# Feed-forward steady turn: one first-layer piece in each gap between a net's layers, and the next gelus behind its third and fourth layer

**Trace summary.** The page is one execution under the profiler, slowest core; times in us unless marked ns, Lnnn a source line. Parts: engine busy times, 40 slices in busy tenths (PEclk is TensorE's granted clock), DMA queues, the critical chain, the costliest instruction groups (busy, mean ns, idle before and its releaser), DMA issues.

```text
span 1654.4 us, 22200 instructions; the slowest of 8 cores (1646.3 to 1654.4 us)
## 1 busy us (share of the span) xinstructions
PE 1330.9 (80%) x7814; PEld 595.7 (36%) x7814; DVE 861.2 (52%) x1035; ACT 1009.5 (61%) x1551; POOL 13.4 (1%) x28
## 2 busy tenths in 40 slices
PE   4656888854499999999999999998897958888841
PEld 2324555533134333222222222222222525555531
DVE  4765788877543431233323223225545547887785
ACT  4544656553222212499999999988896535656641
POOL 1000000010000000000000000000000000000000
PEclk8877999986699999999999999999999979999975
DMA  9300111254300000200200010020005100211112
GB/s 225 93 4 23 52 52 52 92 113 101 78 1 1 1 1 0 103 1 1 95 8 1 1 52 1 1 102 1 1 1 134 52 26 14 89 52 52 52 51 77
DMA packets 12010, 76.78 MB, mean 46 GB/s; under 512 B 1639, under 2 KB 1639, under 8 KB 3584
## 3 DMA queue, kind: packets, MB, share of 16 engines
q1 hardware_dynamic: 8784, 62.94, 11.5%
q0 software_dynamic: 3120, 12.43, 4.6%
HBM read 62.62 MB, written 25.17 MB: 53 GB/s over the span
## 4 chain that ended last, share of the span: by engine, by line
PE 56%; DVE 15%; DVEq 11%; ACT 9%; issue 6%; DMA 2%; ACTq 1%; POOL 0%; SPq 0%; POOLq 0%
PE PS L1040 16%; PE PS L1018 11%; PE PS L811 7%; PE PS L382 4%; PE PS L825 4%; PE PS L404 3%; PE PS L971 3%; DVEq L647 2%; DVEq L640 2%; DVE f1zb L641 2%; ACT f2h L509 2%; ACT PT L1064 1%; DVE f2zb L641 1%; ACT f1h L509 1%; DMA x<-x1d 1%
## 5 line engine op out<-in xcount | busy, mean ns | idle before, releaser
L1064 ACT ACTIVATE PT<-PS,biasP 128x1024 bf16<-128x1024 f32 x512 | 520.1, 1154 | 51.0 <-PE PS L1018 50.5
L1018 PE MATMUL PS<-Q,K 64*128 64x512 bf16 x1024 | 203.0, 386 | 37.9 <-ACT PT L1064 14.2
L1040 PE MATMUL PS<-PT,vals 128*64 128x512 bf16 x1024 | 210.7, 408 | 0.5 <-ACT PT L1064 0.4
L1040 PE MATMUL PS<-PT,ones_c 128*64 128x512 bf16 x1024 | 198.7, 385 | 0.0
L1018 PEld LDWEIGHTS PS<-Q,K 64*128 64x128 bf16 x1024 | 60.8, 93 | 267.7 <-issue 267.7
L1090 DVE RECIPROCAL rec<-PS 128x512 f32<-128x512 f32 x32 | 107.4, 3356 | 90.3 <-PE PS L1040 90.3
L982 DVE SCALAR_TENSOR_TENSOR x<-PS,pk,x 128x256 f32<-128x256 f32 x64 | 27.9, 479 | 216.9 <-PE PS L971 216.3
L404 PE MATMUL PS<-f2h,wcn 128*128 128x256 bf16 x768 | 99.8, 295 | 49.6 <-ACT f2h L509 49.6
L382 PE MATMUL PS<-f1xj,wcn 128*128 128x512 bf16 x512 | 129.0, 402 | 11.0 <-DVE f1xj L564 8.2
L404 PE MATMUL PS<-f1h,wcn 128*128 128x256 bf16 x768 | 101.3, 297 | 42.3 <-ACT f1h L509 42.3
L382 PE MATMUL PS<-f2xj,wcn 128*128 128x512 bf16 x512 | 127.6, 400 | 0.1
(11 more groups left out here) (199 smaller groups left out, 1690.7 us busy)
## 6 DMA issues: line engine op xcount, KB each, us to landing
x<-xs SPq DMA_DIRECT2D x8, 1024.0 KB, 28.2
f1xin<-xs SPq DMA_DIRECT2D x8, 1024.0 KB, 6.5
x1d<-x SPq DMA_DIRECT2D x8, 1024.0 KB, 8.6
x<-x1d SPq DMA_DIRECT2D x8, 1024.0 KB, 9.8
x2d<-x SPq DMA_DIRECT2D x8, 1024.0 KB, 9.8
f2xin<-x2d SPq DMA_DIRECT2D x8, 1024.0 KB, 6.5
y<-x SPq DMA_DIRECT2D x8, 1024.0 KB, 8.7
wpf<-Wpj SPq DMA_DIRECT2D x4, 1024.0 KB, 10.6
```

Of the source, the lines that this page charges most:

```text
L1018: mm = pe.matmul(PS[0:128, s0 + 512 * h:s0 + 512 * h + QBL], KB[kt // 4][64 * h:64 * h + 64, ko:ko + 128], QB[qb][64 * h:64 * h + 64, p * ...
L1040: mm = pe.matmul(PS[64 * h:64 * h + 64, o:o + QBL], vals[:, v:v + 64] if i == 0 else ones_c[:], PT[(gs - 2) % 4][:, h * QBL:(h + 1) * QBL] ...
L1064: act.activation(PT[gs % 4][:], PS[0:128, s0:s0 + 1024], AF.Exp, bias=biasP[:, p:p + 1], scale=0.125).then_inc(sem("t_exp"), 1)
```

**Timings so far.**

| what | value |
|---|---|
| median of 3 runs | 1655.51 us (1655.2 to 1656.71) |
| profiled execution, its own time | 1656.02 us |
| its span, slowest core (core 2) | 1654.4 us |
| PE, ScalarE (ACT), VectorE (DVE) busy over the span | 80%, 61%, 52% |
| PE, DVE, ACT busy in 1460 to 1490 us (f2, steady) | 27.81, 26.41, 15.85 of 30 us |
| granted PE clock there, share of full | 0.90 |

**Reference program.**

```python
def _coupling_net(h):                 # widths 1024 -> 1024 -> 512 -> 256 -> 1
    h = gelu(h @ w1 + b1)
    h = gelu(h @ w2 + b2)
    h = gelu(h @ w3 + b3)
    return sigmoid(h @ w4 + b4)
def _twist(x):
    o_r, o_i, p_r, p_i = split(x, 4, axis=-1)
    return concatenate([p_r, -p_i, -o_r, o_i], axis=-1)

out = x
for _ in range(3):                    # three cycles
    combined = 0.7 * gf + 0.3 * _coupling_net(out)   # gf: one number per sequence
    coupling = 0.1 + adaptive_range * (combined - 0.5) * 2.0
    out = out + coupling * _twist(out)

x = x + 0.5 * ffn(layernorm(x))
x = x + attn(layernorm(x))
x = x + 0.5 * ffn(layernorm(x))
```

**Modification.** In the lists of TensorE and ScalarE, the piece that stood between the nets (t-2, cycle 1) and (t-1, cycle 0) is taken out of there, the later pieces each move up one place, and the net (t-2, cycle 2), which had one piece between its layers, gets two: one between l2 and l3, one between l3 and l4. On ScalarE the gelus of the next z, `("g", t - 1, 1, ...)`, which stood ahead of that net and right behind its l2, now stand behind its l3 and its l4; the same holds in the last turn (t = 8), which has no pieces. VectorE's list, the matmuls, the gelus and their counts are the same.

```diff
@@ tensor_order @@
     for t in range(3, NSL):
-        yield from uv(t, 0) + net(t - 2, 1, uv(t, 1, 2)) + uv(t, 3)
-        yield from net(t - 1, 0, uv(t, 4, 5)) + uv(t, 6) + net(t - 2, 2, uv(t, 7))
+        yield from uv(t, 0) + net(t - 2, 1, uv(t, 1, 2)) + net(t - 1, 0, uv(t, 3, 4))
+        yield from uv(t, 5) + net(t - 2, 2, uv(t, 6, 7))
@@ scalar_order @@
-        yield from uv(t, 0) + net(t - 2, 1, uv(t, 1, 2)) + uv(t, 3)
+        yield from uv(t, 0) + net(t - 2, 1, uv(t, 1, 2))
         if early:
             yield "n2sq", 0
-        yield from net(t - 1, 0, uv(t, 4, 5), after_l3=[("g", t - 2, 2, 0)], after_l4=[("g", t - 2, 2, 1)])
+        yield from net(t - 1, 0, uv(t, 3, 4), after_l3=[("g", t - 2, 2, 0)], after_l4=[("g", t - 2, 2, 1)])
         if early:
             yield from [("n2m2", 0), ("n2sq", 1)]
-        yield from uv(t, 6) + [("g", t - 1, 1, 0)]
-        yield from net(t - 2, 2, uv(t, 7), after_l2=[("g", t - 1, 1, 1)])
+        yield from uv(t, 5)
+        yield from net(t - 2, 2, uv(t, 6, 7), after_l3=[("g", t - 1, 1, 0)], after_l4=[("g", t - 1, 1, 1)])
```

**Estimate beforehand.** It took a ring through all three engines, 36.03 us a turn, as the bound; 1.55 us a turn won (15.5 us), less about 1 us per feed-forward in the last turn, gave -13.5 us: 1642 us, range 1631 to 1659.

**Outcome.** New time over old: 1.0072, so slower.

The changed kernel takes 1668.86 us (median); against the kernel before the ratio is 1.0072, with a 95% interval of 1.0058 to 1.0085: slower by 0.7%, where 1642 us was forecast. One of its four executions, with 1722.8 us, ran in a slow state in which one half of the chip's cores gets a lower clock; it is in the median and not in the ratio. The profiled execution took 1666.04 us, with a span of 1664.5 us.

A forecast was written before the change was run, and what follows sets the result against it.

The forecast's parts named there:

- the ring: Steady turn: third-cycle net, its tanh, `out`, the next slice's z, then the next net bound a turn through three engines, 36.03 us.
- The net shrinks from 10.33 to 9.53 us: Third-cycle net, first matmul to tanh: takes the form of net (t-1, cycle 0), 0.8 us less a turn.
- 0.75 us more goes between z and the net: Between z's end and layer 2, 2.73 us: pieces moved up bring the tanh ahead forward, about 0.75 us should go.
- This holds in five turns of each feed-forward: Steady turns: 1.55 us won a turn, five turns in each of two feed-forwards, 15.5 us.
- the last turn costs about 1 us in each: Last turn, without pieces: four gelus ahead of the tanh that releases `out`, about 1 us later in each feed-forward.
- The likeliest case leaves the clock alone: Whole kernel: the sum of -13.5 us, with no term for the clock; faster by over 0.2% given 0.67.
- the strongest way to the other side: Third-cycle layer 2: clock falls, 5.15 us instead of 3.65, some 2.5 us on the ring, about 1667 us; slower given 0.20.

**Why the prediction was wrong.**

The main cause: the change gathers most of TensorE's idle time of a turn into one stretch, of up to 4.8 us, ahead of the layer 2 of the third-cycle net (t-2, cycle 2); TensorE's clock falls there, and the layer 2 that then runs mostly at 1.2 GHz lies on the ring that sets a turn's length. It took over 4.5 us, in place of 3.65, in 66 of 80 steady turns (5 turns, 2 feed-forwards, 8 cores; 16 of 80 before). Those 66 turns took 35.8 to 37.8 us from one slice's output to the next, the other 14 took 34.5 to 34.9. With 18 useless matmuls put into that idle stretch no layer 2 there was slow; the kernel went from 1.0072 to 0.9942 of the time before, and the time from the first to the last slice's output, both feed-forwards together, from 510.6 to 492.3 us. Eight such matmuls at the same place in the kernel before changed nothing (0.9991, interval 0.9976 to 1.0006).

The kernel before had its slow stretch too, but elsewhere: behind the wait ahead of layer 4, in the next piece (3.62 us in place of 1.89) and the layer 2 of the net (t-2, cycle 1) (4.68 us), with a granted clock of 0.65. TensorE had the lower clock for 24 us of turns 3 to 7 in each feed-forward, 3.4 us of it in third-cycle layer 2s; after the change for 33 and 29 us, 23 and 17 us of it there. What the slow stretch cost at its old place was not tested by itself.

The steps of the prediction:

- *A turn is a ring: third-cycle net, tanh, `out`, the next z, its gelus, the next net.* Right for the changed kernel. For the kernel before it was incomplete. There four gelus of the next z stood ahead of layer 2's gelus in ScalarE's list, and these waited for VectorE: in a turn whose layer 2 started at 1486.70, ScalarE idled 2.55 us until half of that z was ready, and took layer 2's first gelu only at 1491.46.

```profile
1489.85 1.71 ACT L509 ACTIVATE f2h<-f2zb,pk 128x256 bf16<-128x256 f32 x4 [2.55 <-DVE f2zb L644]
...
1491.46 1.53 ACT L516 ACTIVATE f2h2b<-PS,pk 128x256 bf16<-128x256 f32 x4
```

So that layer 2 had time to spare, and its clock didn't matter: with layer 2 at 5.32 us, or at 3.65 us behind eight useless matmuls, turn 3 took 35.9 us. The change took this spare time away.

- *The net shrinks from 10.33 to 9.53 us, and 0.75 us more goes between z and the net, because the pieces move up: 1.55 us a turn, 36.03 to about 34.5 us.* Right as a sum wherever the clock held: with 18 filling matmuls the turns take 34.5 us (35.3 in turn 7 of the first feed-forward), with 9.52 us for the net and 2.05 us from z's end to layer 2. The split owed something to luck. The rows read were of turn 5, with 2.7 us from z to layer 2 and 10.3 us for the net; in turns 4 and 6 of the kernel before these were 2.1 us and 11.1 to 11.2 us (mean of the cores), so that nothing was to be won ahead of the net and 1.6 us in it. Nor does the gain come from the pieces: with the gelus alone moved, full-clock turns had 2.1 us from z to layer 2, 8.7 us for the net, and took 33.7 us. The second piece in the net takes 0.8 us of this back.
- *This holds in five turns of each feed-forward, and the last turn costs about 1 us in each.* Wrong by one turn and by 1 us. Turn 7, which converts no further slice on VectorE, took 34.3 us before already and had nothing to win. With the clock held by the 18 filling matmuls, the distances to the last two outputs, both feed-forwards together, were 3.0 us longer than before, not 2. From the first to the last output, both feed-forwards together, the kernel before takes 500.4 us and the changed one with the 18 filling matmuls 492.3: the gain at full clock is 8.1 us, not 13.5.
- *The likeliest case leaves the clock alone.* This step failed, and turned the sign: the sum had no term for the clock. Its fall was named as the strongest way to the other side, with 2.5 us a turn and about 1667 us, and slower was given one chance in five. It is what happened: two turns of the changed kernel took 11.85 and 9.52 us from layer 2 to the tanh, 2.33 us more where the clock had fallen, and the kernel 1668.86 us. That the two times lie so near is partly luck, for the feed-forwards lost 10.2 us where that case had 11.5, and 2.8 us were lost outside them. Three waits a turn could be read in the trace before, about 2 us each, ahead of layers 2, 3 and 4. The change removes the last two (with the gelus alone moved only the one ahead of layer 3 was gone, with the pieces alone both nearly were). TensorE's work in a turn stays the same, and its idle time came back ahead of layer 2, 16.6 us in three turns in place of 8.5, up to 4.8 us in one wait.

The Trainium skill's page "TensorE: Matmul & The Clock Gate" (section "HAM oscillation — how this bites in real kernels") says that a wait which returns in every step of a loop can throttle TensorE anew in every step, so that the cost is paid each time and not once. The 66 of 80 turns agree with it; it names DMA waits, and here the wait is for ScalarE's gelus.

Of the two halves, moving the pieces alone made the kernel slower (1.004, a slow layer 2 in 80 of 80 turns) and moving the gelus alone faster (0.9982, although that layer 2 was slow in 56 of 80 turns). Putting the last turn's list back alone left the loss as it was (1.0071). Of the 2.8 us that the profiled runs lost outside the feed-forwards' turns no cause was shown; runs of kernels with the same orders there differ by as much. The gelus alone together with filling matmuls were not run.

**What to carry to other kernels.**

When an order change fills small waits of TensorE but leaves its work and the ring's length nearly the same, ask where the idle time goes: added up in one place it can cost the clock, and the clock counts where the instruction behind the wait is on the ring. Look first where the clock is low already: a change can move such a stretch onto the ring. A cheap test is to fill the wait with matmuls that nobody reads: if the kernel gets faster and the instructions behind the wait go back to their full-clock time, the clock was the cost. Before a slack in one list is taken away, see whether it was hiding a slow stretch of another engine.

**What the runs showed of the hardware.**

The length of the last wait alone didn't tell the clock: behind 2.97 and 3.02 us of idle time the same 32 matmuls took 6.54 and 3.65 us in one run, and behind ten filling matmuls and 2.6 to 2.7 us of rest 3.65 and 5.32 us. In the kernel before the clock fell behind a wait of 2.13 us (granted clock 0.65 over the 8.6 us from there). The filling itself was free as long as it fitted: 4.05 us of matmuls in the wait left 0.81 us of it, and the 34.5 us turns were those that the changed kernel had at full clock without them.
